# Two graph layers on one core: GpSimd's gathers also wait, inside a group, for steps of TensorE

**Profiler page.** One profiled execution on the slowest core, in us unless ns is written; L12 is line 12 of the kernel. 1 busy time (PEld: TensorE's weight loads), 2 busy tenths in 40 slices (PEclk: granted clock), 3 DMA queues, 4 the chain that ended last, 5 costly groups with the idle time before them and its releaser, 6 DMA issues.

```text
span 2261.6 us, 61626 instructions
## 1 busy us (share of the span) xinstructions
PE 1931.6 (85%) x14527; PEld 1707.5 (75%) x14528; DVE 1988.4 (88%) x3877; ACT 1418.4 (63%) x3494; POOL 1647.3 (73%) x1735
## 2 busy tenths in 40 slices
PE   1888888888888888888979999899999999999996
PEld 1677777777777777777768888888888888888886
DVE  8899999999999999999759888888888888988886
ACT  3677677777767767777635555555555555555556
POOL 5777777777777777777527777777777777777774
PEclk9999999999999999999768999999999999999998
DMA  6444444444444444444023333332333333333331
GB/s 210 115 138 132 133 135 129 126 136 132 132 135 126 132 132 136 133 132 116 8 81 61 60 58 59 59 59 58 59 59 59 59 59 59 59 59 59 58 59 66
DMA packets 318697, 213.52 MB, mean 94 GB/s; under 512 B 169938, under 2 KB 279074, under 8 KB 318642
## 3 DMA queue, kind: packets, MB, share of 16 engines
q0 software_dynamic: 53184, 112.31, 20.4%
q1 hardware_dynamic: 264608, 100.15, 17.0%
q10 hardware_dynamic: 850, 0.43, 0.1%
HBM read 200.69 MB, written 10.29 MB: 93 GB/s over the span
## 4 chain that ended last, share of the span: by engine, by line
POOL 49%; issue 22%; DMA 13%; DVE 7%; ACT 4%; PE 3%; POOLq 1%; ACTq 1%; DVEq 0%; SPq 0%
POOL msg L680 27%; POOL ring_h L652 21%; DMA ring_h<-h_dram,meta_g 9%; DMA msg<-wx_dram,meta_g 3%; DVE sums L1101 2%; DVE seg_max L1106 2%; ACT banks L808 2%; PE sums L1421 1%; DVE onehot L1085 1%; ACT acc L774 1%; DVE prod L1270 1%; PE sums L1364 1%; POOL wgt L700 0%; DMA wx_dram<-msg 0%; ACTq L756 0%
## 5 line engine op out<-in xcount | busy, mean ns | idle before, releaser
L680 POOL DMA_INDIRECT msg<-wx_dram,meta_g x831 | 792.5, 954 | 303.1 <-issue 246.2
L652 POOL DMA_INDIRECT ring_h<-h_dram,meta_g x831 | 792.7, 954 | 254.5 <-issue 244.6
L1364 PE MATMUL sums<-onehot,prod 128*128 128x128 f32 x3296 | 684.5, 291 | 18.9 <-issue 6.3
L1364 PE MATMUL sums<-onehot,wgt 128*128 128x128 f32 x3296 | 667.8, 286 | 0.0
L1364 PEld LDWEIGHTS sums<-onehot,prod 128*128 128x128 f32 x3296 | 528.3, 202 | 52.8 <-issue 52.0
L1364 PEld LDWEIGHTS sums<-onehot,wgt 128*128 128x128 f32 x3296 | 530.9, 203 | 0.0
L774 ACT ACTIVATE acc<-sums 128x1022 f32 x410 | 420.0, 1024 | 0.1
L808 ACT ACTIVATE banks<-ring_h,sign 128x512 f32<-128x512 f32 x208 | 143.8, 692 | 279.1 <-DMA ring_h<-h_dram,meta_g 279.0
L1383 PEld LDWEIGHTS sums<-neg_ident,seg_max 128*128 128x128 f32 x1664 | 219.2, 192 | 100.0 <-issue 99.5
L1373 PE MATMUL banks<-ident,msg 128*128 128x128 f32 x832 | 136.8, 287 | 165.0 <-DVE msg L1124 164.6
L1101 DVE TENSOR_TENSOR_SCAN sums<-flags,seg_max,banks 4x512 f32<-4x512 bf16 x207 | 264.1, 1276 | 8.7 <-PE banks L1473 3.8
(11 more groups left out here) (213 smaller groups left out, 2877.9 us busy)
## 6 DMA issues: line engine op xcount, KB each, us to landing
msg<-in_edge_attr SPq DMA_DIRECT2D x207, 256.0 KB
flags<-flag_dram SPq DMA_DIRECT2D x52, 512.2 KB
window<-wx_dram SPq DMA_DIRECT2D x832, 2.0 KB
ring_h<-h_dram,meta_g POOLq DMA_INDIRECT x831
msg<-wx_dram,meta_g POOLq DMA_INDIRECT x831
wx_dram<-msg SPq DMA_DIRECT2D x13, 272.0 KB, 2.1
nodes<-in_x SPq DMA_DIRECT2D x6, 512.0 KB, 6.4
h_dram<-acc SPq DMA_DIRECT2D x12, 256.0 KB
```

The costliest lines, as they stand in the source:

```text
L652: pool.indirect_dma_start(hg[0:n, s % HRING, b, :], None, h_dram, bass.IndirectOffsetOnAxis(ap=meta_g[0:n, s, b:b + 1], axis=0)).then_inc( ...
L680: pool.indirect_dma_start(msg[0:n, s, b, :], None, wx_dram, bass.IndirectOffsetOnAxis(ap=meta_g[0:n, s, b:b + 1], axis=0)).then_inc(L1["ga ...
L1364: ins = pe.matmul(where[:, j, bass.ds(off, P)], what[:, slot, b, :], onehot[:, s, b, :], start=(b == 0), stop=(b == GB - 1), skip_group_ch ...
```

**Starting point.**

| what | value |
|---|---|
| time, median of 3 runs | 2257.19 us (2256.83 to 2259.36) |
| the profiled execution: its own time, its span | 2263.35 us, 2261.6 us |
| busy share of the span | VectorE 88%, TensorE 85%, GpSimd 73%, ScalarE 63% |
| chain that ended last, by engine | GpSimd 49%, issue 22%, DMA 13%, VectorE 7% |
| first and last gather of layer 0 start at | 34.5 and 1079.4 us |
| 40.00 to 1080.00 us: busy, granted TensorE clock | VectorE 945 us, TensorE 864 us, GpSimd 787 us; 1.00 |
| 1185.00 to 2230.00 us: the same | TensorE 961 us, VectorE 928 us, GpSimd 779 us; 0.93 |

**Computes.**

```python
h = relu(_layernorm(x))
# layer 0
msg = h[src] + edge_attr
m = segment_max(msg * beta, dst)
e = exp(msg * beta - m[dst])
agg = segment_sum(msg * e / segment_sum(e, dst)[dst], dst)
x = x + (phm_linear(agg) + bias + h)
# layer 1
h = relu(_layernorm(x))
Wx = (h @ W.T).reshape(n, 4, 32)
e = leaky_relu(Wx[src] . a[:32] + Wx[dst] . a[32:], 0.2)
ex = exp(e - segment_max(e, dst)[dst])
out = segment_sum(ex / segment_sum(ex, dst)[dst] * Wx[src], dst)
x = x + elu(out)
```

**Patch.** Layer 0: before the second gather of group g GpSimd waits until TensorE has turned the messages of group g-2. Layer 1: before the second gather it waits until the target logits of group g-1 are found, and before the fourth until the maxima of group g-3 are turned back. (A count of n on a semaphore means that groups 0 to n-1 are done.) `apart` puts a no-op of the engine behind a wait. Nothing else differs.

```diff
@@ gather0, layer 0
                     pool.wait_ge(L0["lifted"], g - (HRING - 1))
                 apart(pool)
                 for b in range(GB):
+                    if b == 1 and later(g, 2):
+                        pool.wait_ge(L0["msgT"], g - 1)
+                        apart(pool)
                     n = real_rows(g, b)
                     if n:
                         pool.indirect_dma_start(hg[0:n, s % HRING, b, :], None, h_dram,
@@ gather1, layer 1
                     pool.wait_ge(L1["multiplied"], g - (RING - 1))
                 apart(pool)
                 for b in range(GB):
+                    if b == 1 and later(g, 1):
+                        pool.wait_ge(L1["targets"], g - 0)
+                        apart(pool)
+                    if b == 3 and later(g, 3):
+                        pool.wait_ge(L1["unturned"], g - 2)
+                        apart(pool)
                     n = real_rows(g, b)
                     if n:
                         pool.indirect_dma_start(msg[0:n, s, b, :], None, wx_dram,
```

**Forecast.** GpSimd, issuing gather behind gather, was taken to bound both layers. First uses of 1.8 and 1.2 us plus 0.8 us allowed for low clock and group 6 made 3.8 us, so 2261.0 us, 8 times in 10 between 2257.5 and 2268 us.

**Outcome.** The kernel now needs 1.8% more time.

The kernel after takes 2297.57 us, median of 8 runs, against 2257.01 us before: 1.0178 times as long, 95% interval 1.0165 to 1.019. It is slower by 40.6 us. The profiled executions have spans of 2298.0 and 2261.6 us, so the traces show 36.4 us of it; that of the kernel before took 2263.35 us, 6 us above the median of its runs.

What follows compares the result with a forecast made beforehand.

Steps and rivals of the forecast that it cites:

- GpSimd bounds both layers, and what it loses moves the end by as much: Both layers: GpSimd issues gather behind gather, 0.95 us each with 0.30 us before it; a delay is never given back.
- The waits and no-ops in themselves cost nothing visible: GpSimd, both layers: the added waits and no-ops themselves add no visible time; the sum holds no term for them.
- Only the first uses bind, 1.8 and 1.2 us: Second gather of group 2 in layer 0 and group 1 in layer 1: unmet waits cost 1.8 and 1.2 us, release included.
- Later the lookup of the target logits ends ahead of the gather, by 0.5 us even where the clock was low, and 0.8 us is enough for all of it: Layer 1 after first use: lookup ends about 2 us ahead, 0.5 us at low clock; 0.8 us allowed, group 6 included.
- The very pair that the forecast held up as safe: Layer 1, second gather: lookup made late by low-clock matmuls ends at 1701.83, gather starts at 1702.32, 0.5 us ahead.
- The rival named in the forecast: Layer 1: low clock holds GpSimd back 0.3 us in 40 stretches, 12 us, time 2272 us; no chance of its own given.
- In layer 0 the wait is met, with 2.0 us to spare: Layer 0's steady part: second gather starts at 517.74, the turn it waits for ended at 515.72, so no cost.

**Why the prediction was wrong.**

The forecast was 2261 us, 8 times in 10 between 2257.5 and 2268 us, with four chances in ten that the kernel is slower by more than 0.2%; it takes 2297.57 us and is slower by 1.8%.

**GpSimd bounds both layers, and what it loses moves the end by as much: right.** The idle time before the 1662 gathers grew by 37.9 us and the span by 36.4 us. With layer 0's wait alone the kernel took 9.9 us more, for 10.2 us of gaps; with the wait for target logits alone 23.4 us more, for 23.2 us.

**The waits and no-ops in themselves cost nothing visible: right.** The wait for the maxima turned back, alone, gave a ratio of 0.9999, and all three waits for one group earlier gave 0.9997.

**Only the first uses bind, 1.8 and 1.2 us: right in kind, too small.** They cost 2.15 and 1.78 us. The forecast put the release, from the end of TensorE's step to the start of the gather that waits for it, at 0.2 us in both, for which no row stood; it takes 0.75 and 0.78 us.

**Later the lookup of the target logits ends ahead of the gather, by 0.5 us even where the clock was low, and 0.8 us is enough for all of it: this step failed first.** It read the slack from the end of TensorE's matmuls to the start of the gather and took any slack above zero as a wait that is met. But from that end to the start of the gather it takes 0.78 us in layer 1 and 0.75 us in layer 0, in each gap that TensorE's end released. In the kernel before, 34 second gathers of layer 1 start less than 0.78 us after the lookup's end, and 5 more start before it. The very pair that the forecast held up as safe, 1701.83 and 1702.32, is 0.29 us short. After the change 37 groups pay for it, 15.0 us.

Their origin is the clock of TensorE. In 35 of the 37, at least three pairs of the sums just ahead of the lookup took 0.55 us or more instead of 0.39 us, as they do where the granted clock is 0.54; of the 159 groups without a gap, 9 did. Such stretches come about every four groups. Before the change GpSimd ran on through them, as nothing held it inside a group. Now its second gather hangs on the lookup, and such a stretch ahead of a lookup takes 0.1 to 1.6 us for good. The rival named in the forecast (a stretch of low clock holds GpSimd back for good, 0.3 us in each of 40, 12 us in all) was this mechanism, at nearly this size; but its 2272 us was left outside the range. This link rests on the traces; the clock was not varied by itself.

**In layer 0 the wait is met, with 2.0 us to spare: true of TensorE, and still not free. This is the second miss, a term that the sum lacked.** The turn ends 2.0 us ahead of the gather, but once in 26 groups (22 in layer 1) the sequencer of GpSimd, which passes the waits and queues gathers ahead of the engine, stands still for some 2.5 us (2.2 us in layer 1) behind a passed wait: in group 28 it takes 3.9 us from that wait to the next group, where 1.4 us is usual. It does so too where all three waits are for one group earlier, at the same groups. What the change took away is the lead that hid it: the sequencer now passes the wait 1.9 us before the gather is due, where those looser waits left 6.9 us. Why it stands still is not known. It costs 8.1 us in layer 0 and 10.7 us in layer 1, 18.8 us, the largest single item.

The Trainium skill describes the two parts, sequencer and queue: by Advanced Engine Details and Errata, "Sequencer and Instruction Queues", the sequencer pushes engine instructions into a queue and reads on, and GpSimd's queue is 8 deep. The traces agree in kind: in the kernel before, the sequencer passes the wait for the lift of group 29 at 194.2 us, and the first gather behind it starts at 206.23 us, 12 us later. At 1.25 us from gather to gather that is nearly ten, more than the eight of the Trainium skill; here the trace decides.

**The main cause:** the signals of TensorE that GpSimd now waits for ahead of a group's second gather come about 2 us before it needs them, which is less than it seems. 0.75 to 0.78 us of that goes to the release, a stretch of low clock takes some 1.6 us (in the kernel before, the lookup ends 2.0 us ahead of the gather, by the median, and 0.4 us where the granted clock was low just before its end), and a stall of the sequencer 2.2 to 2.5 us. The sum over the trace is 3.9 us at first use, 15.5 us of short waits and 18.8 us of late releases, 38.2 us. One group more of distance, with the waits kept, brings the time back to that of before: 2259.34 us against 2260.08 us, ratio 0.9997.

**What to carry to other kernels.**

A wait on an engine that works without a pause is free only with a margin: add the release time (here 0.75 to 0.78 us from the producer's end to the consumer's start), the producer's worst stretch (low clock), and whatever its own sequencer's lead was hiding. Read the slack as a distribution over all groups and not off one or two rows; the trace of before already held 39 groups of layer 1 under 0.78 us. Where a dependence must be added, wait for a signal one group older, if the data allow: that cost nothing here.

**What the runs showed of the hardware.**

- From the end of TensorE's matmul, as the trace has it, to the start of a gather that waits for it: 0.75 us in layer 0, 0.78 us in layer 1. The sequencer's record of the passed wait starts 0.04 us after that end, so most of it lies between sequencer and engine.
- GpSimd's sequencer pauses for about 2.5 us once in 104 gathers of layer 0 and for about 2.2 us once in 88 of layer 1, at the same groups in every kernel here whose trace shows it. One wait and no-op fewer a group in layer 1 don't move it. Its cause was not found.
